# Self-attention and the second cross-attention share one block, and both stages' first loads move into the stage ahead

## What was changed

Block sa and block b become one block: the self-attention's streams are followed in each engine by those of the second cross-attention, with waits on semaphores in place of the meeting of all engines. The meeting between block a and the new block stays. The keys and queries of the self-attention get places in SBUF that are free near the end of block a, so the first two chunks of each (12 DMAs of 256 KB) are issued in the last chunk of block a. The weights, context, first two tiles and first residuals of the cross-attention are loaded during the last window of the self-attention, and VectorE does both parts of the splits of two weight matrices in its last chunk (ScalarE made the high parts before). Zeroing of the cross-attention's key tiles stands between the last unit of the self-attention and its last division. TensorE waits for the last copies out of PSUM (`den_left`) before the cross-attention's first product. Semaphores of the new `early` stage are cleared in a further step at the very end.

```diff
+            if not not_last(n):
+                for kind in range(4):
+                    sp.wait_ge(self.qk_stored[0][kind], NCH // 2 * 16)
+                    sp.wait_ge(self.qk_stored[1][kind], (NCH // 2 - 1) * 16)
+                sp.wait_ge(ff.y_stored[1], NCH // 2 * 16)
+                sp.wait_ge(ln.z_made, NCH * TT)
+                self.then.load_k(sp, 0, 0)
+                sp.wait_ge(ln.turned, NCH * KT)
+                self.then.load_q(sp, 0)
+                sp.wait_ge(self.x_lo_made, (NCH - 1) * KT)
+                self.then.load_k(sp, 0, 1)
+                sp.wait_ge(self.done, (NCH - 1) * self.TILES)
+                self.then.load_q(sp, 1)
...
+class SelfTensors:
+
+
+    K_PARTS = ((0, 2), (1, 2), (2, 3))
+    Q_PARTS = ((0, 0), (1, 1), (2, 0))
+    K_PLACES = ((180, 0, 24, 32), (60, 144, 152, 160))
+    Q_PLACES = (188, 44, 8, 52)
+
+    def __init__(self, st, qk):
+        self.qk = qk
+        self.ks = [[st.put(f"sa_k{u}{q}", [P, HG, CH], self.K_PLACES[u][q], F32R) for q in range(4)] for u in range(2)]
+        self.qs = [st.put(f"sa_q{i}", [P, HG, CH], self.Q_PLACES[i], F32R) for i in range(4)]
...
+    def load_q(self, eng, n):
+        w, q = n // (S // CH), n % (S // CH)
+        for part, kind in self.Q_PARTS:
+            eng.dma_start(raw32(self.qs[n % 4][part * DH:part * DH + DH, :, :]),
+                          self.heads(kind, w, q)).then_inc(self.q_loaded[n % 4], 16)
+
+    def load_k(self, eng, w, q):
+        for part in range(3):
+            self.load_k_part(eng, w, q, part)
+
+    def load_k_part(self, eng, w, q, part):
+        loaded = self.part_loaded[q] if w == 0 else self.k_loaded[w % 2]
+        eng.dma_start(raw32(self.ks[w % 2][q][part * DH:part * DH + DH, :, :]),
+                      self.heads(self.K_PARTS[part][1], w, q)).then_inc(loaded, 16)
...
-                for part, kind in K_PARTS:
-                    load_first_k(sp, 0, part, kind)
-                load_q(sp, 1)
-                put_row(0)
-                for part, kind in K_PARTS:
-                    load_first_k(sp, 3, part, kind)
-                load_q(sp, 3)
-                load_v(sp, 0, slice(2 * TT, 4 * TT))
...
+        mem.load_k(sp, 0, 2)
+        put_row(0)
+        load_v(sp, 0, slice(2 * TT, 4 * TT))
+        mem.load_k(sp, 0, 3)
+        mem.load_q(sp, 3)
...
+            if w == NW - 1 and q == 1:
+                if at == 0:
+                    sp.wait_ge(scored, first_unit[w, 0] * HG)
+                entry.load(sp, at)
+            if w == NW - 1 and q == 2 and at < 6:
+                if at == 0:
+                    sp.wait_ge(scored, first_unit[w, 2] * HG)
+                entry.load(sp, 8 + at)
+            if w == NW - 1 and q == 3 and 4 <= at < 14:
+                if at == 4:
+                    sp.wait_ge(sum_done, len(sums) - 1)
+                    sp.wait_ge(item_read, len(items))
+                    sp.wait_ge(att_stored[0], (len(CHUNKS) // 2 - 1) * 16)
+                entry.load(sp, 10 + at)
+        sp.wait_ge(unit_done, len(UNITS))
+        for lot in range(24, 28):
+            entry.load(sp, lot)
...
+        for i in range(2 * NQ):
+            pool.memset(raw32(ks[i // NQ][i % NQ][STACK:STACK + 1, :, :]), -1.0).then_inc(minus_set, 1)
+            pool.wait_ge(minus_set, i + 1)
...
+        pool.wait_ge(unit_done, len(UNITS))
+        entry.zero(pool, "k_lo")
+        for half in range(2):
+            leave_last(len(CHUNKS) - 1, half)
...
+            at = g - first_unit[NW - 1, NQ - 1]
+            if at == 2:
+                dve.wait_ge(scored, first_unit[NW - 1, NQ - 1] * HG)
+                dve.wait_ge(unit_done, first_unit[NW - 1, 0])
+            if 2 <= at < 2 + 2 * KT:
+                entry.split(dve, at - 2)
+        dve.wait_ge(unit_done, len(UNITS))
+        entry.zero(dve, "k_hi")
+        n = len(CHUNKS) - 1
+        dve.wait_ge(den_left, n + 1)
+        for half in range(2):
+            cols = slice(half * CH // 2, (half + 1) * CH // 2)
+            dve.reciprocal(total[:, n % 2, cols], total[:, n % 2, cols]).then_inc(inverse_done, 1)
...
-                load_q(act, 0)
-                for part, kind in K_PARTS:
-                    load_first_k(act, 1, part, kind)
-                load_v(act, 0, slice(0, TT))
-                load_v(act, 0, slice(TT, 2 * TT))
-                for part, kind in K_PARTS:
-                    load_first_k(act, 2, part, kind)
-                load_q(act, 2)
...
+        load_v(act, 0, slice(0, TT))
+        mem.load_q(act, 2)
+        load_v(act, 0, slice(TT, 2 * TT))
...
+        pe.wait_ge(item_read, len(items))
+        pe.wait_ge(out_left, len(CHUNKS))
+        pe.wait_ge(den_left, len(CHUNKS))
+
+    def rows_stored(sp, m):
+        last = len(CHUNKS) - 1
+        if m == 2:
+            sp.wait_ge(att_stored[0], (last // 2 + 1) * 16)
+            sp.wait_ge(att_stored[1], last // 2 * 16)
+        if m == NCH * TT - TT:
+            sp.wait_ge(att_stored[1], (last // 2 + 2) * 16)
+    return rows_stored
+
+
+class Entrance:
+
+
+
+    def __init__(self, st, x_t, residual, ctx_t, we, wq, wk, wv, v_row, wl, e_row, l_row, e_gain):
...
+        self.wk_sb = st.put("wk_raw", weights, 44)
+        self.x_raw = st.put("x_raw", [P, 2, KT, P], 68)
...
+        self.wv_sb = st.put("wv_raw", weights, 80)
...
+    def load(self, sp, lot):
+        k = lot % KT
+        if lot < 4:
+            sp.dma_start(self.we_raw[:, k, :], self.we[k]).then_inc(self.we_loaded[k], 16)
+        elif lot < 8:
+            sp.dma_start(self.wq_raw[:, k, :], self.wq[k]).then_inc(self.wq_loaded[k], 16)
+        elif lot == 8:
+            sp.dma_start(self.ctx_sb[:, :, :], self.ctx_t).then_inc(self.ctx_loaded, 16)
+        elif lot == 9:
+            sp.dma_start(self.v_bias[0:SK, :], self.v_row).then_inc(self.wv_loaded, 16)
+        elif lot < 14:
+            sp.dma_start(self.wk_sb[:, lot - 10, :], self.wk[lot - 10]).then_inc(self.ctx_loaded, 16)
+        elif lot < 18:
+            sp.dma_start(self.wv_sb[:, lot - 14, :], self.wv[lot - 14]).then_inc(self.wv_loaded, 16)
+        elif lot < 20:
+            m = lot - 18
+            sp.dma_start(self.x_raw[:, m], self.x_t[:, :, m * P:m * P + P]).then_inc(self.x_loaded[m], 16)
+        elif lot < 22:
+            sp.dma_start(self.res[:, lot - 20, :], self.residual[:, lot - 20, :]).then_inc(self.res_loaded[lot - 20], 16)
+        elif lot < 24:
+            sp.dma_start(self.rows[:, lot - 22, :], (self.e_row, self.l_row)[lot - 22]).then_inc(self.rows_loaded, 16)
+        else:
+            sp.dma_start(self.y1[:, 4 + k, :], self.wl[k]).then_inc(self.wl_loaded[k], 16)
+
+    def split(self, dve, k):
+        if k < KT:
+            dve.wait_ge(self.we_loaded[k], 16)
+            dve.tensor_copy(self.we_hi[:, k, :], self.we_raw[:, k, :]).then_inc(self.we_hi_done, 1)
+            dve.wait_ge(self.we_hi_done, k + 1)
+            dve.tensor_tensor(self.we_lo[:, k, :], self.we_raw[:, k, :], raw32(self.we_hi[:, k, :]),
+                              ALU.subtract).then_inc(self.we_lo_done, 1)
+            return
+        k -= KT
+        gain = self.e_gain[:, k:k + 1]
+        dve.wait_ge(self.wq_loaded[k], 16)
+        dve.tensor_scalar(self.wq_hi[:, k, :], self.wq_raw[:, k, :], gain, 1.0, ALU.mult,
+                          ALU.mult).then_inc(self.wq_hi_done, 1)
+        dve.wait_ge(self.wq_hi_done, k + 1)
+        dve.scalar_tensor_tensor(out=self.wq_lo[:, k, :], in0=self.wq_raw[:, k, :], scalar=gain,
+                                 in1=raw32(self.wq_hi[:, k, :]), op0=ALU.mult,
+                                 op1=ALU.subtract).then_inc(self.wq_lo_done, 1)
+
+    def zero(self, eng, name):
+        keys = {"k_hi": self.k_hi, "k_lo": self.k_lo}[name]
+        eng.memset(raw32(keys[:, :, :, :]), 0.0).then_inc(self.zeroed, 1)
...
-        if first:
+        if not enter:
+            sp.dma_start(ctx_sb[:, :, :], ctx_t).then_inc(ctx_loaded, 16)
+            for kt in range(2):
+                sp.dma_start(wk_sb[:, kt, :], wk[kt]).then_inc(ctx_loaded, 16)
             sp.dma_start(c["cols"][:, :], first).then_inc(cols_loaded, 16)
-        load_x(0)
...
-        for kt in range(2, KT):
-            act.dma_start(wk_sb[:, kt, :], wk[kt]).then_inc(ctx_loaded, 16)
-        if enter:
+        if not enter:
+            for kt in range(2, KT):
+                act.dma_start(wk_sb[:, kt, :], wk[kt]).then_inc(ctx_loaded, 16)
             for kt in range(KT):
-                act.dma_start(we_raw[:, kt, :], we[kt]).then_inc(we_loaded[kt], 16)
-        for kt in range(KT):
-            act.dma_start(wq_raw[:, kt, :], wq[kt]).then_inc(wq_loaded[kt], 16)
-        if enter:
-            for kt in range(KT):
-                act.wait_ge(we_loaded[kt], 16)
-                act.copy(we_hi[:, kt, :], we_raw[:, kt, :]).then_inc(we_hi_done, 1)
+                act.dma_start(wq_raw[:, kt, :], wq[kt]).then_inc(wq_loaded[kt], 16)
...
+        early = Stage(nc, "early", ctx)
+        mem = SelfTensors(early, qk)
...
```

(156 more changed lines are left out.)

664 lines of the change are left out of this document (260 added, 404 removed).

## What the kernel has to compute

```python
# layer 0
x = cross_attention(x, ctx, causal) ; x = layer_norm(x + q) ; x = x + W2 @ gelu(W1 @ x)
# layer 1
h = ln1(x); q, k, v = split(h @ qkv_w.T + b)
x = x + softmax(causal(q @ k.T * scale)) @ v @ attn_proj_w.T + b      # self-attention
h = ln2(x); q = h @ q_w.T; k = enc @ k_w.T; v = enc @ v_w.T
x = x + softmax(q @ k.T * scale) @ v @ ca_proj_w.T + b                # second cross-attention
h = ln3(x); x = x + gelu(h @ fc_w.T) @ proj_w.T
```

## Baseline

| | before |
|---|---|
| time, median of 3 runs (range) | 3688.93 us (3687.18 to 3689.54) |
| the profiled execution: time, span | 3690.18 us, 3688.4 us |
| TensorE matmul busy | 3547.5 us, 96% of the span |
| VectorE busy | 1894.8 us, 51% |
| ScalarE busy | 1448.3 us, 39% |
| GpSimd busy | 1193.5 us, 32% |
| mean granted TensorE clock | 0.984 of full |
| block sa, first to last instruction | 1319.42 to 2449.89 us |

### One profiled run, no edit

How to read it: one execution, slowest core, us unless ns; L and a number is a source line. 1 busy time by engine, 2 the same in 40 slices (tenths; PEclk the granted TensorE clock), 3 DMA queues, 4 the chain that set the end, 5 groups by cost and what they waited for, 6 DMA issues and landing times. The chain is left out here.

```text
span 3688.4 us, 56381 instructions
## 1 busy us (share of the span) xinstructions
PE 3547.5 (96%) x21224; PEld 2621.4 (71%) x21224; DVE 1894.8 (51%) x3925; ACT 1448.3 (39%) x2696; POOL 1193.5 (32%) x915
## 2 busy tenths in 40 slices
PE   8998999999999989999999999978999899999999
PEld 7987888888878854544544544447888778888887
DVE  6996333333322257666666666626777633333332
ACT  5776111111222225555555555544656541111111
POOL 3566200000221124545545445455555351000000
PEclk9999999999999979999999999989999999999999
DMA  3444111111245462313312322131222140100000
GB/s 116 137 124 132 58 52 51 50 56 56 64 146 186 179 155 70 90 44 79 90 45 76 90 57 64 27 103 54 71 80 82 58 140 35 35 34 34 34 34 23
DMA packets 227363, 286.67 MB, mean 78 GB/s; under 512 B 26390, under 2 KB 110102, under 8 KB 227120
## 3 DMA queue, kind: packets, MB, share of 16 engines
q1 hardware_dynamic: 222032, 275.52, 24.9%
q10 hardware_dynamic: 5088, 7.87, 0.8%
HBM read 173.49 MB, written 109.31 MB: 77 GB/s over the span
## 5 line engine op out<-in xcount | busy, mean ns | idle before, releaser
L1035 ACT ACTIVATE sa_pt<-sa_sc 128x512 f32<-128x512 f32 (+3 forms) x1280 | 607.6, 537 | 476.9 <-PE sa_sc L1099 471.0
L996 DVE TENSOR_REDUCE sa_part_max<-sa_mp 128x1 f32<-128x512 f32 x768 | 482.2, 682 | 157.3 <-PE sa_mp L1087 156.7
L1087 PE MATMUL sa_mp<-sa_ks,sa_qs 96*128 96x512 f32 (+3 forms) x1280 | 475.7, 391 | 23.0 <-DMA sa_qs<-qk 15.4
L1099 PE MATMUL sa_sc<-sa_qs,sa_ks 97*128 97x512 f32 (+3 forms) x1280 | 490.7, 401 | 7.2 <-ACT sa_pt L1035 5.7
L1099 PEld LDWEIGHTS sa_sc<-sa_qs,sa_ks 97*128 97x128 f32 x1280 | 238.6, 190 | 296.0 <-ACT sa_pt L1035 151.9
L999 DVE CUSTOM_DVE_ANT_0 sa_scrap<-sa_mp,sa_mask_row 128x128 bf16<-128x128 f32 (+3 forms) x512 | 234.9, 486 | 183.9 <-PE sa_mp L1087 180.0
L1087 PEld LDWEIGHTS sa_mp<-sa_ks,sa_qs 96*128 96x128 f32 x1280 | 247.4, 194 | 114.3 <-DVE sa_part_max L996 48.8
L332 ACT ACTIVATE b_ff_act_out<-b_banks,cols 128x512 f32<-128x512 f32 x128 | 88.3, 690 | 577.4 <-PE b_banks L82 577.4
L338 DVE CAST b_ff_h_hi<-b_ff_act_out 128x512 fp32r<-128x512 f32 x128 | 74.6, 583 | 457.7 <-ACT b_ff_act_out L332 457.7
L955 POOL TENSOR_TENSOR sa_acc<-sa_acc,sa_pt 128x1024 f32<-128x1024 f32 x128 | 301.7, 2380 | 20.5 <-ACT sa_pt L1035 19.6
L332 ACT ACTIVATE a_ff_act_out<-a_banks,cols 128x512 f32<-128x512 f32 x128 | 88.3, 690 | 557.9 <-PE a_banks L82 557.9
(11 more groups left out here) (241 smaller groups left out, 7747.2 us busy)
## 6 DMA issues: line engine op xcount, KB each, us to landing
sa_ks<-qk SPq DMA_DIRECT2D x90, 256.0 KB, 4.1
sa_qs<-qk SPq DMA_DIRECT2D x90, 256.0 KB, 4.6
a_ff_raw<-norm_t SPq DMA_DIRECT2D x64, 256.0 KB, 5.1
qk<-a_ff_w_hi SPq DMA_DIRECT2D x12, 1024.0 KB, 4.2
qk<-a_ff_w_lo SPq DMA_DIRECT2D x12, 1024.0 KB, 6.5
a_x_raw<-in_x_t SPq DMA_DIRECT2D x32, 256.0 KB, 3.7
a_res<-in_x SPq DMA_DIRECT2D x32, 256.0 KB, 3.5
y_a<-a_normed SPq DMA_DIRECT2D x32, 256.0 KB, 2.1
```

The costliest lines, as they stand in the source:

```text
L996: dve.tensor_reduce(found, mp[:, i % MP, 0:width], AX_X, ALU.max).then_inc(item_read, 1)
L1035: act.activation(pt[:, g % PT, h, start:CH], sc[:, (g * HG + h) % SC, start:CH], ACT.Exp, scale=SCALE).then_inc(exp_done, 1)
L1087: pe.matmul(mp[:, i % MP, 0:width], qs[0:STACK, n % QR, h, t * P:t * P + P], ks[0:STACK, u, h, block_ * CH:block_ * CH + width], start=Tru ...
L1099: pe.matmul(sc[:, (g * HG + h) % SC, start:CH], ks[0:STACK + 1, u, h, k * P:k * P + P], qs[0:STACK + 1, n % QR, h, start:CH], start=True, ...
```

## Forecast, written ahead of the run

TensorE is busy 96% of the span, so only its waits at the two seams can be won: 11 + 14 - 1 = 24 us, 3688.9 - 24 = 3665 us, with 3656 to 3674 us in 8 of 10 cases.

## On the chip

Run time went down by 0.79%.

| | before | after |
|---|---|---|
| time, median of 4 (range) | 3688.80 us (3687.18 to 3689.54) | 3659.43 us (3657.60 to 3660.94) |
| profiled execution: time, span | 3690.18, 3688.4 us | 3660.94, 3659.2 us |
| TensorE matmul busy | 3547.5 us, 96% | 3542.0 us, 97% |
| VectorE busy | 1894.8 us | 1911.1 us |
| mean granted TensorE clock | 0.984 | 0.988 |

The change made the kernel faster by 29.4 us; the ratio of the times is 0.9921, 95% interval 0.9907 to 0.9935. The number of matmuls is the same (21224). A seam is a place where one stage hands over to the next: the first lies between block a and the self-attention, the second between the self-attention and the second cross-attention.

A forecast was written before the change was run, and what follows sets the result against it.

The forecast's parts named there:

- First handover: Between block a and the self-attention: keys and queries already in SBUF let matmuls start near 1319.6 us, 10 to 11 us gone.
- emptier queues: First steps of the self-attention, where the DMAs were full: less load on them may give another 1 us.
- Second handover: Between self-attention and second cross-attention: first entering product at 2452.2 instead of 2466.3 us, 14 us earlier.
- the product that makes the keys: Second seam: key product starts near 2445.4 us and takes an estimated half of its 7 us at full clock.
- The clock after the second handover: Second seam: a clock that falls in the 3 us wait before the first entering product costs 1 or 2 us.
- shorter waits: Second seam: less waiting for residuals gives back as much as the fallen clock costs, 1 or 2 us.
- The further clearing of semaphores: End of the kernel: clearing more semaphores adds about 1 us.
- the clock would still fall at the first handover: First seam: clock still falls in the remaining wait of about 4.6 us; first steps, at 0.50 before, shift as a whole.

## Looking back

### Why the prediction was right

The prediction said 3665 us, 24 us less, in a range of 3656 to 3674; measured were 3659.43 us, 29.4 us less. The main cause of the gain is that TensorE no longer waits long at the two places where one stage hands over to the next. The stretch from its last product of the first block to the first score of the self-attention went from 33.31 to 21.39 us. The stretch from its last product of the self-attention to the first product on the self-attention's output went from 21.64 to 7.26 us. That is 26.30 us together. With both handovers put back, while the stages still shared a block and two weight matrices were still split early, the kernel took 3691.15 us (11 runs, 3680 to 3699) beside 3688.18 us for the kernel before (ratio 1.0001, 0.9991 to 1.0012), with 33.61 and 21.62 us in the two stretches. Both lengths came again wherever a profiled kernel had the same handover: 21.39 to 21.41 us in four kernels with the early loads of keys and queries against 33.31 to 33.67 us in three without, and 7.26 us in all three kernels with the second handover as changed.

- First handover, predicted 10 to 11 us and perhaps 1 more from emptier queues: 11.92 us. Loading the first keys and queries in the stage ahead does it. With them alone put back, TensorE's wait was 15.08 us again for a query load and the stretch 33.67 us. The row of maxima, which the first score needs and which passes through the same DMA queues, then kept TensorE waiting for 1.89 us, and 1.18 us in the kernel before; the changed kernel doesn't have this wait.
- Second handover, predicted as a chain from the last unit over VectorE's zeroing, two reciprocals, GpSimd's last multiply and the split of the first tile, 14 us gained: 14.38 us. The chain was foreseen at 7.5 us and measured at 7.26 us, and TensorE's last wait, 1.76 us, was for just that split. Two different waits were removed together: with the loads alone late the first product came 4.93 us later, with the meeting and the landed stores alone 7.65 us later.
- In the same place the prediction sized the product that makes the keys too short. It took half of its 7 us for the full clock, so 3.5 us and a wait of 3 us behind it; it took 4.47 us, and the wait was 1.76 us. This cost nothing, because the chain over VectorE and GpSimd ended later.
- The early split of the weight matrices had no term in the prediction. The gain needs it: with VectorE's splits after the last division the first product came 6.49 us later.
- The clock after the second handover was predicted to cost 1 to 2 us and shorter waits to give as much back, so nothing. The stretch to the first query product became 1.67 us shorter in the profiled execution (23.91 to 22.24 us, at a granted clock of 0.89 instead of 0.77 in its first 15 us). But in two other kernels with this handover unchanged it took 23.88 and 23.89 us at 0.77. So nothing is what the change itself brought here, as predicted, and the 1.67 us are luck of this execution.
- The further clearing of semaphores was put at 1 us; the end of the kernel became 0.69 us longer.
- The terms of the prediction, 11 + 14 - 1 = 24 us, were thus 11.92 + 14.38 - 0.69 = 25.61 us. The other 3.59 us of the 29.20 us between the two profiled executions are 1.67 us before the first query product, 1.74 us in the first block, which are there 205 us before the first early load is issued, and 0.61 us in the last stage, less 0.43 us lost in the self-attention. No run ties them to the change; the first block took 1311.28 to 1314.42 us in six edited kernels.
- The prediction expected that the clock would still fall at the first handover, and put it on the wait there. It did fall, to 0.50. But with 14 more matmuls in that wait, idle time 1.59 instead of 4.71 us, it fell all the same, some 2 us into the first steps. A wait of 4.71 us is therefore not needed for it, and what brings it down in those steps stays open.

The weak point of the forecast is one it did not see: how far the time moves with the clock in stretches that the change doesn't touch. The last eight tiles of the cross-attention took 87.8 us in the profiled executions of the kernel before and of the changed one. In the edited kernels, with the same instructions there, they took 87.5 us once, 90.4 us twice and 93.9 to 94.0 us three times; in the first 10 us in which they differ the granted clock was 0.83 in the changed kernel and 0.55 in one of those that took longest. With the early loads of keys and queries undone the kernel lost 21 us (3680.35 us) though the handover lost 12.28 us. The four runs of the changed kernel lay within 3.3 us. Those of the kernel before lay within 2.4 us beside them, but 12 and 15 further runs spread over 7.2 and 8.9 us. So 26 us of the 29.4 us are shown by the two handovers; that the remaining 3 us would come again in other runs is not shown.

### What to carry to other kernels

Where a stage hands over to the next, list the waits that stand behind one another (landing of stores, meeting of engines, first loads, first splits) and take them away together: here the late first loads of either stage, the meeting with the landed stores, and the late splits, each put back alone, cost the handover 5 to 12 us. Judge a small variant by the length of the stretch that it edits, read from the trace, because steps of the clock elsewhere moved whole times by 6 us; and look for the same stretch in a second kernel that leaves it alone, because the clock moved one of them by 1.65 us. Prepare operands for the next stage in a stretch where the engine idles, and look at what the engines around it do then.

### What the runs showed of the hardware

VectorE's work between SBUF tiles slowed down beside GpSimd's. With the splits after the last division, a copy of 128x512 took 0.41 us with GpSimd idle and 1.48 us beside its adds; the subtraction 0.69 and 1.63 us. In the changed kernel the early splits ran beside GpSimd's long adds, in VectorE's and GpSimd's timelines:

```profile
2393.21 0.36 DVE L1270 CAST b_we_hi<-b_we_raw 128x512 fp32r<-128x512 f32 x1
...
2401.03 2.59 DVE L1278 TENSOR_SCALAR b_wq_hi<-b_wq_raw,cols 128x512 fp32r<-128x512 f32 x1
2403.65 2.74 DVE L1281 SCALAR_TENSOR_TENSOR b_wq_lo<-b_wq_raw,cols,b_wq_hi 128x512 fp32r<-128x512 f32 x1
...
2395.12 10.72 POOL L990 TENSOR_TENSOR b_sa_acc<-b_sa_acc,b_sa_pt 128x1024 f32<-128x1024 f32 x4 [0.33 <-ACT b_sa_pt L1080]
```

The scaled copy took 2.59 us there, and 0.48 us with GpSimd idle in the kernel with the late splits; GpSimd's own adds went from 2.38 to 2.68 us. No engine waited for the early splits, and with the late ones TensorE waited 8.25 us. The Trainium skill, SBUF — State Buffer, section "Who interferes with whom", says that the two engines share one pair of ports as an exclusive lock, held for a whole instruction. By that rule, the traces agree: VectorE's operations lengthened to about one of GpSimd's each (2.6 us beside adds of 2.68 us, 1.48 us beside adds of 1.44 us).

The granted clock of the same instructions differed between executions: 0.83 or 0.55 over 10 us of the last tiles, and some 3 us more in the self-attention in two of the eight profiled executions. In each of these cases TensorE had gaps there. In a third place, the 15 us behind the second handover, the granted clock was 0.89 once and 0.77 twice with the same handover ahead, and TensorE's records show it busy all the time. The Trainium skill, TensorE: Matmul & The Clock Gate, section "What's actually happening", says that what the chip watches runs free of the kernel's start, so that the point where the clock turns is different from run to run; the runs of one kernel at 3673 to 3675 and at 3680 to 3682 us fit that, but no run here isolates it.
